# Convolution and attention on 8 cores: blocks 1 to 7 moved from 128x64 to 64x64 TensorE tiles, with their preparation at the block's start

### What does this kernel compute?

```python
# x: (32, 56, 56, 64); depthwise 3x3 convolution with the centre tap left out, plus x
x = conv_general_dilated(x, (kernel * mask)[:, :, None, :], (1, 1), 'SAME', feature_group_count=64) + x
xf = x.reshape(B, 3136, 64)
f, g, h = xf @ kernel_f, xf @ kernel_g, xf @ kernel_h      # 8, 8 and 64 features
s = einsum('bnd,bmd->bnm', g, f)
beta = softmax(s, axis=-1)
o = einsum('bnm,bmc->bnc', beta, h)
return gamma * o.reshape(x.shape) + x
```

### Which lines change?

All blocks but block 0 use the 64x64 tiles. The features of a later block are made at unit 0 of a block, into the first of the two banks of VectorE's sum (`acc_ps`), and the sample of the next block's queries into the second; both wait until the last sum of the block before is made, and VectorE splits the features and reads the sample before it adds the block's tiles into these banks. VectorE takes in GpSimd's sum at unit 22, no longer after the last tile; in blocks 1 to 6 GpSimd adds seven tiles instead of five. Of the eight tap products that GpSimd made for itself in each of blocks 1 to 6 ScalarE makes six, at units 3, 6, 9, 12, 15 and 18. The check of a block's o, a pass of its own on ScalarE on these tiles, is at unit 11. Five warming matmuls instead of three stand at the start.

```diff
@@ -77,7 +77,7 @@
 POOL_CONV = [4, 5, 6] + list(range(BLOCKS, ALL))
 TAP_SLOTS = 8
 PRODUCTS = 24
-WARMING, WARMING_COLS = 3, 336
+WARMING, WARMING_COLS = 5, 336
 UNITS_AHEAD = 2
 EARLY_SUMS = [0, 4, 7, 9, 12, 16, 0]
 FIRST_IN_BANKS = 18
@@ -85,10 +85,12 @@
 EARLY_EXTRA = {1: 1, 8: 3, 12: 5, 16: 6}
 FIRST_SAMPLE, FIRST_TURN = 17, 19
 ALWAYS = ("sample", "shift", "invert")
-QUARTERS_FROM = BLOCKS + 1
+QUARTERS_FROM = 1
 KH = KT // 2
-CHECK_AT = 12
-SAMPLE_EARLY, SHIFT_EARLY = 4, 1
+CHECK_AT = 11
+EARLY_CHUNKS = 4
+OWN_PRODUCTS = 2
+PRODUCTS_AT = [3, 6, 9, 12, 15, 18]
 
 
...
 
-    if a <= BLOCKS:
-        return {"features": 2, "keep_values": 5, "split": 5, "sample": 9, "shift": 10, "invert": 11}
-    return {"sample": SAMPLE_EARLY, "shift": SHIFT_EARLY, "invert": 9}
+    return {"features": 0, "sample": 0, "keep_values": 1, "split": 0, "shift": 0, "invert": 9}
 
 
 def feature_tiles(c):
@@ -124,10 +124,21 @@
 
     if a == 0:
         return []
-    if a <= BLOCKS:
-        return [1, 5, 9, 13, 17]
-
-    return [1, 4, 7, 10, 13, 16, 19, 21] if a < LAST else [1, 3, 6, 8, 11, 13, 16, 19]
+    if a < BLOCKS:
+        return [1, 4, 7, 10, 13, 16, 19]
+    return [1, 3, 6, 8, 11, 13, 15, 17, 19] if a == BLOCKS else [1, 3, 6, 8, 11, 13, 16, 19]
+
+
+def pool_plan(a):
+
+    tiles = [("tile", m) for m in pool_units(a)]
+    if a >= BLOCKS:
+        return tiles
+    taps = [("tap", k) for k in range(len(TAPS))]
+    plan = tiles[:1] + taps[:OWN_PRODUCTS]
+    for tile, tap in zip(tiles[1:], taps[OWN_PRODUCTS:]):
+        plan += [tile, tap]
+    return plan
 
...
-        return self.turn_ps[:, (a + 1) % 2, :]
+        return self.turn_ps[:, 1, :] if a == 0 else self.acc_ps[:, 0, :]
 
     def den_ps(self):
 
@@ -275,8 +288,12 @@
     def sample_of(self, Q):
 
 
-        a = Q - 1
-        return self.acc_ps[:, 0, :] if in_quarters(a) else self.prep_of(max(a, 0))
+        return self.acc_ps[:, 1, :] if in_quarters(Q - 1) else self.prep_of(0)
+
+    def smax_of(self, Q):
+
+
+        return self.acc_ps[:, 0, FG:FG + 2 * NT] if in_quarters(Q - 1) else self.smax[:, :]
 
 
...
                     turn_queries(Q, bank)
-                elif step_at(a, "features", m):
-                    pe.wait_ge(s["o_copied"], a)
-                    features(B, bank)
+
+            def ahead(u):
+
+
+                a, m = divmod(u, UNITS)
+                B, Q = prepared_in(a), query_in(a)
+                if step_at(a, "features", m):
+                    pe.wait_ge(s["dve_sums"], SUMS.total[a - 1])
+                    features(B, mem.prep_of(a))
                 elif Q is not None and step_at(a, "sample", m):
-                    if B is not None:
-                        pe.wait_ge(s["stacked"], 2 * (B + 1))
-                    if in_quarters(a):
-                        pe.wait_ge(s["dve_sums"], SUMS.joined[a - 1])
-                    else:
-                        pe.wait_ge(s["o_copied"], a)
-                    sample(Q, mem.sample_of(Q))
+                    sample_next(a)
+
+            def behind(u):
+
+
+                a, m = divmod(u, UNITS)
+                if prepared_in(a) is not None and query_in(a) is not None and step_at(a, "sample", m):
+                    sample_next(a)
+
+            def sample_next(a):
+                pe.wait_ge(s["dve_sums"], SUMS.total[a - 1])
+                sample(query_in(a), mem.sample_of(query_in(a)))
 
             done = 0
@@ -764,8 +792,9 @@
             for u in range(QUARTERS_FROM * UNITS, total_units):
                 if made < u + 2 < total_units:
                     scores(u + 2)
+                ahead(u)
                 weighted(u)
-                beside(u)
+                behind(u)
             last_denominators()
             if first:
 
@@ -829,6 +858,15 @@
                 act.activation(grid(mem.tap_out[:, n % TAP_SLOTS, :]), tap_view(mem, B, r, c), ACT.Copy,
                                scale=mem.taps[:, 3 * r + c:3 * r + c + 1]).then_inc(s["products"], 1)
 
+            def late_product(B, k):
+
+                n = POOL_CONV.index(B) * len(TAPS) + k
+                r, c = TAPS[k]
+                act.wait_ge(s[f"x_loaded_{BLOCKS}"], 16)
+                act.wait_ge(s["conv_pool"], n - TAP_SLOTS + 1)
+                act.activation(grid(mem.tap_out[:, n % TAP_SLOTS, :]), tap_view(mem, B, r, c), ACT.Copy,
+                               scale=mem.taps[:, 3 * r + c:3 * r + c + 1]).then_inc(s["late_products"], 1)
+
             def keep_features(B, bank):
 
...
                     keep_ends(BLOCKS)
-                elif first and (a, m) == (BLOCKS, 20):
-                    keep_ends(LAST)
+                if a and m in PRODUCTS_AT and prepared_in(a + 1) is not None:
+                    late_product(prepared_in(a + 1), OWN_PRODUCTS + PRODUCTS_AT.index(m))
                 if first and extra_in(a, m) is not None:
                     keep_extra(extra_in(a, m), u)
-                if first and m == CHECK_AT and in_quarters(a - 1):
+                if first and m == CHECK_AT and a and in_quarters(a - 1):
                     check_o(a - 1)
             keep_o(LAST)
...
 
-            def add_pool_sum(a, to):
+            def add_pool_sum(a):
 
                 acc = mem.acc_ps[:, :, 0:BP]
                 dve.wait_ge(s["pool_sums"], SUMS.pool[a, pool_units(a)[-1]])
                 dve.wait_ge(s["dve_sums"], SUMS.joined[a] - 1)
-                dve.tensor_tensor(to, acc, mem.acc_pool[:, :, :], ALU.add).then_inc(s["dve_sums"], 1)
+                dve.tensor_tensor(acc, acc, mem.acc_pool[:, :, :], ALU.add).then_inc(s["dve_sums"], 1)
 
             def add_up(a, m):
...
                     before = mem.p[:, (a * FULL + mine[0]) % SLOTS, :, :]
+                    if prepared_in(a) is not None:
+                        dve.wait_ge(s["stacked"], 2 * (prepared_in(a) + 1))
+                    if query_in(a) is not None:
+                        dve.wait_ge(s["shifted"], query_in(a) + 1)
                 dve.wait_ge(s["dve_sums"], SUMS.dve[a, m] - 1)
-                if a == LAST and m == FULL - 1:
+                if m == FULL - 1:
+                    after(dve, s["den_folded"], a - 1)
                     to = mem.total[:, :, :]
                 dve.tensor_tensor(to, before, tile, ALU.add).then_inc(s["dve_sums"], 1)
-                if a == LAST and m == join_at(a):
-                    add_pool_sum(a, acc)
+                if m == join_at(a):
+                    add_pool_sum(a)
 
             def invert(a):
                 if a == LAST:
@@ -1164,13 +1201,12 @@
                     shift(Q)
                 elif (a, m) == (0, FIRST_TURN - 1) and Q is not None:
                     keep_queries(Q)
-                elif Q is not None and step_at(a, "shift", m):
+                if step_at(a, "split", m):
+                    split(B, mem.prep_of(a), range(4))
+                if Q is not None and step_at(a, "shift", m):
                     shift(Q)
                 if step_at(a, "invert", m):
                     invert(a - 1)
-                for j in range(4):
-                    if step_at(a, "split", m - j):
-                        split(B, mem.prep_of(a), [j])
 
             done = 0
...
         def _(pool):
-            def convolve_tap(B, k, made_here):
+            def convolve_tap(B, k):
 
                 r, c = TAPS[k]
                 n = POOL_CONV.index(B) * len(TAPS) + k
                 tap = grid(mem.tap_out[:, n % TAP_SLOTS, :])
+                late = POOL_CONV.index(B) - EARLY_CHUNKS
+                if late < 0:
+                    made_here, products, count = n >= PRODUCTS, "products", n + 1
+                elif k < OWN_PRODUCTS:
+                    made_here, products = True, "products"
+                    count = EARLY_CHUNKS * len(TAPS) + late * OWN_PRODUCTS + k + 1
+                else:
+                    made_here, products = False, "late_products"
+                    count = late * len(PRODUCTS_AT) + k - OWN_PRODUCTS + 1
                 if made_here:
```

More of the change, by code:

```diff
@@ L170, in __init__ @@
                 else:
-                    self.dve[a, m] = d + max(k, 1) + (a == LAST and m > join_at(a))
+                    self.dve[a, m] = d + max(k, 1) + (m > join_at(a))
             d = self.dve[a, FULL - 1]
-            if a == LAST:
-                self.joined[a] = self.dve[a, join_at(a)] + 1
[L175 to L180, removed]
+            if a == 0:
+                d += 1
+                self.dve[a, FULL] = d
+                d += 1
+                self.joined[a] = self.total[a] = d
+            else:
+                self.joined[a] = self.dve[a, join_at(a)] + 1
+                self.total[a] = d
+                d += a < LAST
+                self.dve[a, FULL] = d
             for k, m in enumerate(pool_units(a)):
@@ L218, in __init__ @@
         self.fg = sb("fg", [128, 2, PAIRS * POS], BF16)
-        self.f_left = sb("f_left", [128, PAIRS, 2 * LEFT], BF16)
+        self.f_left = sb("f_left", [128, 2 * LEFT], BF16)
```

(31 more changed lines are left out.)

### What does the profiler show before the change?

How to read it: one execution, slowest core, us unless ns; L and a number is a source line. 1 busy time by engine, 2 the same in 40 slices (tenths; PEclk the granted TensorE clock), 3 DMA queues, 4 the chain that set the end, 5 groups by cost and what they waited for, 6 DMA issues and landing times.

```text
span 451.4 us, 9053 instructions; the slowest of 8 cores (448.4 to 451.4 us)
## 1 busy us (share of the span) xinstructions
PE 423.2 (94%) x3262; PEld 160.1 (35%) x3262; DVE 380.2 (84%) x503; ACT 355.1 (79%) x469; POOL 329.3 (73%) x255
## 2 busy tenths in 40 slices
PE   7797899999999999999999999999999999999991
PEld 3443343332333323333233233343434434343340
DVE  6756787999998899997999988699797979799983
ACT  4866377778786777777777777799999989999982
POOL 4888994398894997958979535176686767777872
PEclk9989699999999999999999999999999999999996
DMA  7300000002011021110211101101011111002010
GB/s 186 138 2 1 0 1 0 5 10 64 5 46 31 1 55 23 33 43 3 50 28 29 44 14 44 25 9 47 5 32 26 32 26 34 24 4 53 5 37 31
DMA packets 35410, 14.09 MB, mean 31 GB/s; under 512 B 30624, under 2 KB 35104, under 8 KB 35232
## 3 DMA queue, kind: packets, MB, share of 16 engines
q1 hardware_dynamic: 35360, 13.46, 12.3%
HBM read 6.92 MB, written 3.54 MB: 23 GB/s over the span
## 4 chain that ended last, share of the span: by engine, by line
PE 78%; DVE 7%; ACT 7%; issue 6%; DMA 1%; SPq 0%; DVEq 0%; ACTq 0%
PE turn_ps L648 29%; PE turn_ps L641 22%; PE s_ps L605 9%; PE s_ps L598 6%; ACT p L797 3%; DVE acc_ps L1104 3%; PE acc_ps L500 2%; PE turn_ps L519 2%; PE turn_ps L633 1%; PE turn_ps L500 1%; PE acc_ps L519 1%; ACT o L810 1%; DVE y L967 1%; PE turn_ps L629 1%; DMA x<-in_x 1%
## 5 line engine op out<-in xcount | busy, mean ns | idle before, releaser
L797 ACT ACTIVATE p<-s_ps 128x896 f32<-128x896 f32 x336 | 295.6, 918 | 54.8 <-PE s_ps L605 48.5
L1104 DVE TENSOR_TENSOR acc_ps<-acc_ps,p 128x896 f32<-128x896 f32 x202 | 221.9, 1099 | 17.8 <-ACT p L797 1.1
L648 PE MATMUL turn_ps<-p,h 128*64 128x448 f32 x768 | 169.9, 558 | 0.0
L1239 POOL TENSOR_TENSOR acc_pool<-acc_pool,p 128x896 f32<-128x896 f32 x57 | 122.1, 2142 | 30.2 <-ACT p L797 29.2
L641 PE MATMUL turn_ps<-p,h 64*64 64x448 f32 x1152 | 133.3, 536 | 5.1 <-ACT o L810 4.6
L1224 POOL TENSOR_TENSOR y<-y,tap_out 128x448 f32<-128x448 f32 x70 | 84.6, 1209 | 7.5 <-POOL y L1224 0.5
L1239 POOL TENSOR_TENSOR acc_pool<-p 128x896 f32<-128x896 f32 x13 | 29.0, 2228 | 64.7 <-ACT p L797 64.7
L648 PEld LDWEIGHTS turn_ps<-p,h 128*64 128x64 f32 x768 | 45.6, 136 | 71.5 <-issue 70.5
L605 PE MATMUL s_ps<-fg 51*128 51x448 bf16 x384 | 58.2, 357 | 3.2 <-ACT p L797 2.4
L641 PEld LDWEIGHTS turn_ps<-p,h 64*64 64x64 f32 x1152 | 42.7, 134 | 42.7 <-issue 26.4
L598 PE MATMUL s_ps<-fg 51*64 51x448 bf16 x576 | 55.7, 353 | 0.6
(11 more groups left out here) (116 smaller groups left out, 310.8 us busy)
## 6 DMA issues: line engine op xcount, KB each, us to landing
rden<-rden_hop SPq DMA_DIRECT2D x26, 112.0 KB, 2.9
out<-out_block SPq DMA_DIRECT2D x13, 224.0 KB, 2.2
x<-in_x SPq DMA_DIRECT2D x1, 1682.0 KB, 11.4
x<-in_x SPq DMA_DIRECT2D x6, 232.0 KB, 6.0
fg<-stack SPq DMA_TRANSPOSE x52, 2.3
den_terms<-left_hop SPq DMA_DIRECT2D x26, 3.5 KB, 2.2
x<-in_x SPq DMA_DIRECT2D x1, 290.0 KB, 2.9
out<-out_block SPq DMA_DIRECT2D x2, 112.0 KB, 1.7
```

The lines of the kernel that those rows point to most:

```text
L648: mm = pe.matmul(mem.o_of(a)[ch, 0:BP], mem.h[:, q, m, ch], mem.p[:, (a * FULL + m) % SLOTS, i, :], start=(m == 0), stop=False)
L797: act.activation(mem.p[:, n % SLOTS, :, :], mem.s_ps[:, u % 2, :, 0:BP], ACT.Exp)\
L1104: dve.tensor_tensor(to, before, tile, ALU.add).then_inc(s["dve_sums"], 1)
L1239: pool.tensor_tensor(mem.acc_pool[:, :, :], before, tile, ALU.add).then_inc(s["pool_sums"], 1)
```

### How long did it take before?

| what | value |
|---|---|
| time, median of 3 runs | 453.47 us (453.18 to 454.3) |
| profiled execution, its own time | 453.16 us |
| its span | 451.4 us on the slowest core, 448.4 to 451.4 on all |
| busy: TensorE, VectorE, ScalarE, GpSimd | 423.2, 380.2, 355.1, 329.3 us (94, 84, 79, 73%) |
| chain that ended last | TensorE 78%, VectorE 7%, ScalarE 7% |
| copies of o for blocks 0 to 7 | from 80.6 to 287.2 us, so 29.5 us a block |
| copies of o for blocks 8 to 13 | from 312.2 to 439.1 us, so 25.4 us a block |

### What happened to the run time?

Faster: a run takes 2.3% less time than it did.

The changed kernel takes 443.14 us, against 453.36 us for the kernel before over all its runs beside it: a ratio of 0.9773 (95% interval 0.9756 to 0.9789), 10.2 us faster. The forecast was 447.6 us.

What follows compares the result with a forecast made beforehand. TensorE bound the blocks before, and ScalarE was to bind blocks 1 to 6 after. 453.5 us less 2.4 (blocks 1 to 6) and 3.5 (block 7) made 447.6 us, range 442.5 to 455.5.

Steps and rivals of the forecast that it cites:

- TensorE bounds the blocks before.: Kernel before, where the change acts: TensorE busy 29.69 of 29.9 us in block 2, 28.91 of 29.4 in block 3.
- The 4.1 us of TensorE time: Blocks 1 to 7: the change was to remove about 4.1 us of TensorE time from each block.
- The bound passes to ScalarE, and only 0.4 us a block is left.: Blocks 1 to 6: ScalarE becomes the bound at 28.7 to 29.4 us a block, leaving 2.4 us of gain in all.
- 3.6 us of products and 0.7 of copies: ScalarE, blocks 1 to 6: six products, value copy and extras, added to block 9's 24.06 us, make 28.4 us a block.
- Block 7 gives 3.5 us, since it makes no products.: Block 7: only TensorE's feature products are added to block 9's time, so an estimated 26 us for 29.5.
- Not in the sum: The forecast's sum, 453.5 - 2.4 - 3.5 = 447.6 us, counted gains in blocks 1 to 6 and block 7 only.
- The two warming matmuls are worth under 1 us.: Start of the kernel: two further warming matmuls fill a wait for the input and cost or give under 1 us.
- The other side: Block starts: GpSimd or VectorE falls behind, ScalarE waits or TensorE's clock falls; 1.5 us a block more, 457 us; slower 0.18.

### Why was the prediction right, and where it missed?

**The outcome and its main cause.** The change made the kernel faster, 443.1 us for 453.4, and the main cause is that TensorE no longer changes its tile form between scores and weighted sum. In blocks 1 to 7 it went back and forth between 51x128 and 128x64 tiles and took 2.14 us for two units; with 64x64 tiles for both it takes 0.945 us for one, which is about 3.0 us less for the 24 units of a block. With the scores alone put back into wide tiles in these blocks, a unit took 1.21 us and the kernel 471.5 us: two changes of 0.13 us in each unit, with the engine busy without a pause in blocks 2 and 3. Of the 3.0 us a block some 1.6 came through in blocks 2 to 6. Blocks 2 to 6 gave 8.1 us in all, block 7 gave 2.8, blocks 8 to 12 gave 2.6, and block 1 lost 3.7. The change also gave GpSimd more tiles of the sum, took that sum in earlier and moved the check of o; no run undid these alone, and what they gave or cost within these numbers is open.

**"TensorE bounds the blocks before."** Right. It was busy 28.6 to 29.7 us of the 29.1 to 29.9 of a block. The 4.1 us of TensorE time that were to go from each of blocks 1 to 7 were too many: the changes of form made 3.0, and the busy time of blocks 2 to 6 fell by 2.3 to 2.9 us. The nearest reading of before, 29.4 us for block 3 less 25.4 for block 9, counts the feature matmuls (1.22 us) as gone, which block 9 doesn't have and the changed blocks keep. The forecast time does not rest on this term, since ScalarE was to bind first.

**"The bound passes to ScalarE, and only 0.4 us a block is left."** This is the step that missed, by its size more than its direction. ScalarE does set the pace where it makes a product, but narrowly: three units and a product take it 2.95 us, and three units take TensorE 2.84. The forecast took ScalarE's busy time in a block with small tiles, 24.06 us, and added 3.6 us of products and 0.7 of copies, and some idle time: 28.7 to 29.4 us a block. Blocks 2 to 6 took 27.6 to 28.2, a gain of 1.6 us each where 0.4 were forecast. The 24.06 us was no measure of what ScalarE needs. There TensorE handed it an exponential every 0.945 us, and each one stood in the record with its full 0.92 us. With work waiting, the exponentials follow each other after 0.80 us, so that the end of one lies beside the start of the next in the record; 24 of them need about 19 us and not 22. With the added work ScalarE was busy 26.5 to 26.9 us, 2.6 more and not 4.3. The Trainium skill, ScalarE: Activation LUTs, What ACT_TABLE_LOAD costs, says that ACTIVATEs back to back overlap by about 93 ns; the trace shows 0.12 us between the length (0.92) and the distance (0.80), and the trace is what counts here. With the six products left out of ScalarE altogether (the convolution then incomplete) the kernel took 441.2 us, 2 us less, so the products cost 2 us in all and not the 3.6 us a block of the sum. What a block could gain there was also held down by VectorE, whose total of the block before kept TensorE waiting 1.8 us at the start of blocks 4 and 6. That ScalarE takes them pays: with all of them on GpSimd the kernel took 465.3 us.

**"Block 7 gives 3.5 us, since it makes no products."** Near: 2.8 us. It took 27.0 us, 1 us over the estimate, and was 29.8 before, not 29.5.

**Not in the sum: block 1.** It was forecast to gain 0.4 us and became 3.7 us longer. The features now stand at its first unit and wait for VectorE's total of block 0, and VectorE is behind at the end of that block: it finished this total at 83.1 us (at 83.4 in the kernel before, where nothing at the start of the block waited for it), TensorE stood for 3.99 us, and afterwards its granted clock was 0.50, the lower of the two levels (1.2 GHz), for some 6 us, so that the eight feature matmuls took 2.24 us for 1.22. With features and sample of this block moved to its fourth unit the block took 27.7 us for 33.0 and the kernel 441.3, which shows the wait, with the clock after it, as the cause. But 3.4 of these 5.3 us came back in block 2, where VectorE's next total was late and the clock fell again.

**Not in the sum: blocks 8 to 12.** They had the small tiles before and still gave 2.6 us. TensorE used to stand for 0.92 us before each block's first weighted sum, until o was copied, and made the sample some units later. Now the sample (0.40 us) lies in that gap, between waits of 0.34 and 0.18 us. That explains about 0.4 of the 0.5 us a block. This is read from the two traces; no run undid it alone.

**"The two warming matmuls are worth under 1 us."** Right. The first convolution products ended 2.6 us earlier, and nothing clear of it was left at the end of block 0, at 75.4 us with five and 75.5 with three; with three the kernel took 442.7 us, in one run.

**The other side.** The danger named was that GpSimd or VectorE falls behind and TensorE idles until its clock falls. The mechanism is real, and was seen in the run with all products on GpSimd: VectorE waited 15.4 us in five blocks for GpSimd's sum, TensorE stood up to 5.0 us before the features, and three of the blocks came to 32.3 to 32.9 us on the core with these waits. In the changed kernel it happens in block 1 alone, on all cores.

**The total.** The gain was 10.2 us where 5.9 were forecast, and misses on both sides are in it: blocks 2 to 6 gave 6.1 us more than forecast and blocks 8 to 12 gave 2.6 that were not counted, while block 1 missed by 4.1 us the other way and block 7 by 0.7. That 443.1 us lies in the range, 0.6 us above its lower end, is in part luck: without the 3.7 us lost in block 1 it would by this sum have been about 439.4, below it.

### What carries over to other kernels?

Two kinds of matmul that take turns should use the same tile form where, as here, the columns cost the same in it: every change of form costs, here 0.13 us. Before work is added to an engine that another one paces, take what one instruction needs from a stretch where it has work waiting (start to start), not its busy time. And whatever is put at a block's first unit ties TensorE to the slowest chain of the block before; the price is the wait and then the clock.

### What did the runs show of the hardware?

- A change between 64x64 and 51x128 tiles cost TensorE 0.13 us, twice a unit: 1.21 us a unit for 0.945. In the kernel before, with 51x128 and 128x64 tiles, pairs of units took 2.14 us, 0.25 us more than two units in one form (2 x 0.945), for two changes.
- After waits of 3.99 and 3.75 us before the features the granted clock fell to the lower level (0.50 of the full one, 1.2 GHz, from 143.0 to 149.5 us in the run with all products on GpSimd). It fell after a wait of 2.56 us too (0.51 from 111.0 to 113.5 us, with block 1's features moved). With six products left out TensorE waited 1.8 us at the start of block 6 on all eight cores; on two of them the clock fell (0.58 from 221.7 to 223.7 us on one), and on the others the features took their 1.22 us of the full clock. In blocks 3 to 6 of the kernel after, where TensorE stands for 0.6 to 0.95 us in that place, it stayed at 1.00.
- An exponential of 128x896 is 0.92 us long alone and takes 0.80 us in a row. Its recorded length was 0.97 us on the mean in blocks 2 to 6 of the kernel after (0.92 before), while the distance from one to the next shrank, so the length in the record and the need of the engine move apart.
